# Attention rounds written out, against the same rounds in hardware loops

### What does this kernel compute?

```python
def _L0_attn_ref(hidden_states, w_qa, g_qa, w_qb, w_kva, g_kva, w_kvb, w_o):
    q_c = rmsnorm(hidden_states @ w_qa, g_qa)
    q = (q_c @ w_qb).reshape(b, s, NH, QK).transpose(0, 2, 1, 3)
    q_nope, q_rope = (q[..., :ND], q[..., ND:])
    kv = hidden_states @ w_kva
    k_c, k_rope = (kv[..., :KVR], kv[..., KVR:])
    k_c = rmsnorm(k_c, g_kva)
    kst = (k_c @ w_kvb).reshape(b, s, NH, ND + VD).transpose(0, 2, 1, 3)
    k_nope, v = (kst[..., :ND], kst[..., ND:])
    ...
    q_rope = q_rope * cos + rotate_half(q_rope) * sin
    k_rope = k_rope * cos + rotate_half(k_rope) * sin
    ...
    scores = jnp.einsum('bhqd,bhkd->bhqk', query, key_s) * scaling
    attn = jax.nn.softmax(scores, axis=-1)
    out = jnp.einsum('bhqk,bhkd->bhqd', attn, v)
    out = out.transpose(0, 2, 1, 3).reshape(b, s, NH * VD)
    return out @ w_o

h = h + _L0_attn_ref(_layernorm(h, axis=-1), ...)
```

### Which lines change?

On TensorE, VectorE and ScalarE the 32 rounds of the attention were written out one after the other, with every wait value and address a constant. Now round 0, round 27 and round 31 stay written out; rounds 1 to 26 are a hardware loop of 13 iterations with two rounds each, and rounds 28 to 30 a loop of 3 iterations with one round. In the loops the round number is a register, and wait values, addresses and the choice of buffers are computed from it. The work on data is the same.

```diff
             start()
-            for t in range(ROUNDS):
-                run(t, t < ROUNDS - HEADS)
+            run(0, True)
+            with eng.Fori(1, ROUNDS - HEADS - 2, 2) as t:
+                run(t, True, 1)
+                run(t + 1, True, 0)
+            run(ROUNDS - HEADS - 1, True)
+            with eng.Fori(ROUNDS - HEADS, ROUNDS - 1) as t:
+                run(t, False)
+            run(ROUNDS - 1, False)
```

### What did one profiled run look like?

One profiled execution on the slowest core, in us unless ns is written; L12 is line 12 of the kernel. 1 busy time (PEld: TensorE's weight loads), 2 busy tenths in 40 slices (PEclk: granted clock), 3 DMA queues, 4 the chain that ended last, 5 costly groups with the idle time before them and its releaser, 6 DMA issues. The chain is left out here.

```text
span 2105.0 us, 35399 instructions
## 1 busy us (share of the span) xinstructions
PE 1933.4 (92%) x11794; PEld 1067.3 (51%) x11794; DVE 1314.2 (62%) x2805; ACT 756.6 (36%) x2051; POOL 277.5 (13%) x612
## 2 busy tenths in 40 slices
PE   5778888858999999999999999999999999959999
PEld 2344444434555555555555555555555555525554
DVE  2666666645666666666666666666666666666664
ACT  3344444424333333333333333333333333332221
POOL 2354444420000000000000000000000000023332
PEclk8899999978999999999999999999999999989999
DMA  5111221003232232322233222232232222243332
GB/s 139 40 41 40 42 47 49 19 1 91 56 75 56 57 57 68 56 56 56 57 75 56 57 54 62 66 54 56 56 75 56 38 38 43 41 133 81 80 80 70
DMA packets 250642, 124.94 MB, mean 59 GB/s; under 512 B 240272, under 2 KB 240528, under 8 KB 248336
## 3 DMA queue, kind: packets, MB, share of 16 engines
q1 hardware_dynamic: 246192, 94.71, 22.0%
q10 hardware_dynamic: 4320, 28.51, 4.4%
HBM read 56.07 MB, written 8.39 MB: 31 GB/s over the span
## 5 line engine op out<-in xcount | busy, mean ns | idle before, releaser
L1084 PE MATMUL out_ps<-m_h,ot_h 128*128 128x512 f16 x1024 | 388.2, 379 | 4.1 <-DVE ot_l L883 4.1
L1086 PE MATMUL out_ps<-m_h,ot_l 128*128 128x512 f16 x1024 | 388.1, 379 | 0.0
L1085 PE MATMUL out_ps<-m_l,ot_h 128*128 128x512 f16 x1024 | 388.1, 379 | 0.0
L933 DVE SCALAR_TENSOR_TENSOR resid<-out_ps,resid 128x512 f32<-128x512 f32 x256 | 177.0, 691 | 283.9 <-PE out_ps L1086 280.0
L798 ACT ACTIVATE ot_h<-av_ps 128x512 f16<-128x512 f32 x128 | 76.4, 597 | 742.3 <-PE av_ps L1106 742.3
L1275 POOL MEMSET fpower<- 128x1 f32 x1 | 0.1, 98 | 1401.4 <-POOLq L717 1401.4
L862 ACT ACTIVATE prob<-s_ps,nmx 128x128 f32<-128x128 f32 x512 | 180.1, 372 | 5.8 <-DVE nmx L959 5.8
L1084 PEld LDWEIGHTS out_ps<-m_h,ot_h 128*128 128x128 f16 x1024 | 100.3, 98 | 129.6 <-issue 13.4
L1085 PEld LDWEIGHTS out_ps<-m_l,ot_h 128*128 128x128 f16 x1024 | 100.2, 98 | 129.2 <-issue 18.6
L1086 PEld LDWEIGHTS out_ps<-m_h,ot_l 128*128 128x128 f16 x1024 | 100.2, 98 | 120.8
L954 DVE TENSOR_REDUCE mx<-s_ps 128x4 f32<-128x512 f32 x128 | 88.5, 691 | 74.7 <-PE s_ps L1069 74.7
(11 more groups left out here) (239 smaller groups left out, 4015.7 us busy)
## 6 DMA issues: line engine op xcount, KB each, us to landing
wide<-heads_in ACTq DMA_DIRECT2D x30, 928.0 KB, 5.2
wide<-x_in SPq DMA_DIRECT2D x32, 512.0 KB, 6.0
tower_out<-result SPq DMA_DIRECT2D x16, 512.0 KB, 2.6
stage<-wb_in SPq DMA_DIRECT2D x8, 512.0 KB, 9.2
resid<-wqk_in SPq DMA_DIRECT2D x1, 2304.0 KB, 11.0
zt<-z SPq DMA_TRANSPOSE x128, 2.4
turned<-halves SPq DMA_TRANSPOSE x128, 3.0
wide<-heads_in SPq DMA_DIRECT2D x2, 928.0 KB, 4.6
```

What stands on the lines that cost most here:

```text
L933: dve.scalar_tensor_tensor(out=resid[:, at], in0=out_ps[hf][:, :], scalar=1.0 / (O_S * M_S), in1=resid[:, at], op0=ALU.mult, op1=ALU.add). ...
L1084: pe.matmul(out_ps[hf][:, :], ot_h[:, h, :], m_h[:, at], start=h == 0, stop=False)
L1085: pe.matmul(out_ps[hf][:, :], ot_h[:, h, :], m_l[:, at], start=False, stop=False)
L1086: last = pe.matmul(out_ps[hf][:, :], ot_l[:, h, :], m_h[:, at], start=False, stop=h == HEADS - 1)
```

### How fast was the old version?

| what | value |
|---|---|
| time, median of 3 runs | 2108.86 us (2106.81 to 2109.85) |
| the profiled execution's own time | 2106.81 us |
| its span | 2105.0 us, 35399 instructions |
| TensorE matmuls busy | 1933.4 us (92%) |
| VectorE busy | 1314.2 us (62%) |
| ScalarE busy | 756.6 us (36%) |
| granted TensorE clock, mean | 0.971 |

### What was predicted before the run?

The prediction took TensorE to bound the attention and summed 2108.9 + 25 (softmax chain) + 20 (TensorE's address arithmetic) = 2154 us. It forecast 2152 us, 8 times in 10 within 2107 to 2225 us.

### Did it help?

Run time went up by 1.0%.

| | kernel before | changed kernel |
|---|---|---|
| time, median | 2109.36 us | 2132.14 us (2131.09 to 2133.24) |
| ratio | | 1.0103, 95% interval 1.0078 to 1.0128 |
| profiled span | 2105.0 us | 2128.6 us |
| instructions executed | 35399 | 42839 |
| mean granted TensorE clock | 0.971 | 0.974 |

The changed kernel is slower by about 23 us. It does the same work on data: the page after has the same 11794 matmuls and the same busy times to within 5 us, and 7440 more instructions that count as no work.

The account below looks back on a forecast made before the run.

Parts of the forecast that it names:

- TensorE is the bound, other engines can give back little: Attention stage: TensorE sets the pace; removing anything from other engines gives back at most its 30.6 us of waits.
- Back edges cost nothing on TensorE: Attention loops: sixteen back edges (13 and 3) on each of three engines, counted as 0 us on TensorE.
- The softmax chain grows by 0.8 us, for 25 us: Scores to transposed probabilities: seven small steps grow by 0.11 us each, paid whole at 31 TensorE waits, about 25 us.
- TensorE's own arithmetic costs 20 us: TensorE's sequencer computing addresses before short score matmuls: estimated 0.2 us on 108 looped score steps, about 20 us.
- The strongest rival: Register work hides behind long matmuls, less code fetched, earlier transposes: half of 30.6 us goes, near 2094 us; faster 0.14.

### Why was the prediction right, and which of its steps failed?

The prediction was 2152 us, in a range of 2107 to 2225 us, slower with chance 0.72. The kernel took 2132.14 us against 2109.36 us. The direction and the range were right; the forecast loss of 43 us was nearly twice the measured 23 us, because one of its two terms wasn't there. The other had about the right size for another reason than the one given, which was luck.

**Main cause.** In the first slot of each looped round TensorE's sequencer computes four round-dependent values (slot, group, side, token offset), 0.69 us of register instructions, directly in front of the first query matmul, at a place where it has just been held by a late transposing DMA and has no work queued ahead. By the starts of matmuls this costs 1.00 us in one round and 1.05 to 1.11 us in the next. Over the attention that stretch grew by 27.5 us; the waits for the two DMAs went from 31.4 to 27.7 us, which leaves 23.8 us, against 24.3 us by which the attention grew. With the four values computed before the round's first scores, and all else looped, the kernel took 2118.21 us in place of 2132.14 us, and the attention grew by 10.8 us in place of 24.3 us.

**TensorE is the bound, other engines can give back little.** It said that TensorE paces the attention, so that only its own delays and its waits for transposes count. That held: with only VectorE and ScalarE looped the kernel stayed at 1.0012 (1.0000 to 1.0024) and its attention grew by 5.5 us; with only TensorE looped it rose to 1.0055 (1.0038 to 1.0072) and its attention grew by 18.2 us.

**Back edges cost nothing on TensorE.** It counted 0 us for them, by the even rounds of the feed-forward loop. That held. In the changed kernel the gaps behind a back edge and in the other round are alike (0.77 to 0.81 us), and no program code was fetched between 640 and 1640 us. With the loads of raw weights in the rounds cut to 8 columns (2091.19 us) the gap was 0.53 us in the round behind a back edge and 0.22 us in the other, but that comes from the register groups ahead of it, 571 ns in the one and 284 ns in the other, and not from the branch.

**The softmax chain grows by 0.8 us, for 25 us.** This step failed. It took the 0.15 us between small steps of the feed-forward stage for the price of a wait on a computed value. These are VectorE and the transposes' issues (SPq) in a slot of the kernel before, then the same in the changed kernel:

```profile
994.95 0.69 DVE L954 TENSOR_REDUCE mx<-s_ps 128x4 f32<-128x512 f32 x1 [0.42 <-PE s_ps L1069]
995.67 0.17 DVE L959 TENSOR_SCALAR nmx<-mx 128x4 f32<-128x4 f32 x1
999.48 1.19 SPq L778 DMA_TRANSPOSE zt<-z  x1
1000.85 1.23 SPq L785 DMA_TRANSPOSE turned<-halves  x1
```

```profile
1006.50 0.69 DVE L960 TENSOR_REDUCE mx<-s_ps 128x4 f32<-128x512 f32 x1 [0.30 <-PE s_ps L1075]
1007.23 0.17 DVE L965 TENSOR_SCALAR nmx<-mx 128x4 f32<-128x4 f32 x1
1011.03 1.19 SPq L784 DMA_TRANSPOSE zt<-z  x1
1012.41 1.23 SPq L791 DMA_TRANSPOSE turned<-halves  x1
```

From the maximum to the first transpose it is 4.53 us in both, to the second 5.90 and 5.91 us. Over rounds 1 to 26 the median to the first transpose is 4.53 us in three of a round's four slots in both kernels, and 5.06 us before against 4.99 us now in its first slot. The chain grew by 0.01 us, not by 0.8. The two small steps stand as close as before (1006.50 to 1007.23, 0.73 us, against 0.72 us), since the computed wait value is made beside the reduction: VectorE's register group for it (L962, 52 ns) starts at 1006.5 us, while the reduction runs to 1007.19 us. The 0.15 us of the feed-forward stage are something else. There the register groups run beside the step before as well (L87), but a semaphore instruction of its own follows (L88), by which the helper for dependent steps raises a second semaphore. In front of the step at 1999.68 us, whose predecessor ends at 1999.53 us:

```profile
L87 DVEq FUSED_REGOPS  x1: 46/46/46, 1999.3 to 1999.3; - x1
L88 DVEq EVENT_SEMAPHORE  x1: 21/21/21, 1999.6 to 1999.6; - x1
1999.68 0.17 DVE L1325 TENSOR_TENSOR mask<-left,logits 128x8 f32<-128x8 f32 x1
```

In the attention the small step behind the maximum carries its wait for the maximum itself.

**TensorE's own arithmetic costs 20 us.** The size was near, by luck: the place was wrong, and so was the spread. It put 0.2 us on each of 108 score steps (the loops cover 29 rounds, which is 116), with the short score matmuls as the weak spot. No score matmul had a gap in which TensorE waited for no engine and no DMA; the loss is 26 times about 1 us in front of the long query matmuls. What decides here is not how long the next matmul is, but how much new arithmetic stands in front of it against the sequencer's lead, the time by which it is ahead of the matmuls: with the loads cut to 8 columns and no late transposes in these rounds, the same four groups started 0.42 and 0.12 us ahead of the last rotary weight load in turn, and the loss fell from 1.00 us to 0.38 and 0.70 us.

**The strongest rival was a faster kernel, near 2094 us, from less code to fetch.** The code fetched fell from 1.71 to 0.60 MB and the transposes did not land earlier: their medians are 2.4 and 3.0 us in both.

### What carries over to other kernels?

In this kernel the loop on the pacing engine cost what its sequencer computed beyond its lead over the matmuls; a wait that had just held it had taken that lead, and register work done while long matmuls were queued was hidden. Look for the values that a round computes once and lazily, and have them computed while long instructions are still queued: here that took back some 14 us of the 23 without unrolling. Price register work by what starts late in the timeline (start to start), not by the number of register instructions, and don't carry a gap between dependent steps over from a stage that synchronizes in another way.

### What did the runs show of the hardware?

Register instructions of TensorE's queue have rows of their own in the view of a source line: a single ALU_OP took 32 to 36 ns, a fused group 37 to 245 ns. In the first slot of a round, with four fused groups (693 ns) in front, the query's first weight load started at 1031.15 us, after the last of them; no matmul behind them was issued in the meantime. The Trainium skill (Advanced Engine Details and Errata, Sequencer Loop) says that other engine instructions can be read and queued while a control instruction executes. This trace shows no such overlap for register groups that stand ahead in the same queue; what it does show is matmuls queued earlier that run on.

Behind the branch no wait for code is seen: the changed kernel fetched none between 640 and 1640 us. The branch of the loop on the three engines (count, min/median/max ns):

```profile
L770 ACTq COMPARE_BRANCH  x13: 40/45/59, 626.9 to 1679.4; - x13
L770 PEldq COMPARE_BRANCH  x13: 76/208/217, 628.0 to 1680.4; - x13
L770 DVEq COMPARE_BRANCH  x13: 50/56/74, 632.2 to 1684.6; - x13
```

The Trainium skill (Advanced Engine Details and Errata, Control Flow Timing) gives about 108 ns for a compare-and-branch. The measured medians are 45, 56 and 208 ns, so no engine of this kernel was at that figure, and TensorE was at about twice that.

The loads weigh more than the loops: with the 928 KB loads of raw weights in the rounds cut to 8 columns and all rounds written out, the kernel took 2080.22 us, 1.65% less than before (0.9835, 0.9819 to 0.9852), and TensorE's waits for the two transposes in the attention fell from 31.4 to 9.9 us. What makes up the rest of the gain was not measured.
